# A two-layer graph network on one core: two more blocks split into high and low parts, and a reordered sixth row

**Profiler page.** One profiled execution on the slowest core, in us unless ns is written; L12 is line 12 of the kernel. 1 busy time (PEld: TensorE's weight loads), 2 busy tenths in 40 slices (PEclk: granted clock), 3 DMA queues, 4 the chain that ended last, 5 costly groups with the idle time before them and its releaser, 6 DMA issues.

```text
span 473.0 us, 4941 instructions
## 1 busy us (share of the span) xinstructions
PE 439.5 (93%) x1724; PEld 285.4 (60%) x1724; DVE 357.9 (76%) x546; ACT 239.1 (51%) x314; POOL 39.2 (8%) x46
## 2 busy tenths in 40 slices
PE   4688999999999968999999999899999999999994
PEld 0022434443465544657786677678788888888873
DVE  0020437979699595979667879899999998999793
ACT  1000000003427026735457678868979788888871
POOL 1010101010200200011001110100011010101011
PEclk9559599999999989999999999999999999999999
DMA  8999999899994999999877877899999999997001
GB/s 338 418 417 418 421 420 419 325 427 391 423 411 155 386 422 381 398 422 422 362 256 290 323 283 292 339 335 353 364 379 374 398 362 406 359 412 279 22 1 45
DMA packets 24648, 161.43 MB, mean 341 GB/s; under 512 B 2864, under 2 KB 3376, under 8 KB 5552
## 3 DMA queue, kind: packets, MB, share of 16 engines
q1 hardware_dynamic: 23472, 159.15, 84.5%
q10 hardware_dynamic: 1152, 1.97, 1.1%
HBM read 159.01 MB, written 2.10 MB: 341 GB/s over the span
## 4 chain that ended last, share of the span: by engine, by line
PE 65%; DMA 13%; DVE 11%; SPq 5%; issue 3%; ACT 2%; POOL 0%; DVEq 0%; ACTq 0%; POOLq 0%
PE bank L859 21%; PE bank L875 13%; PE bank L877 13%; PE bank L876 13%; DMA blocks<-adj_in 7%; DVE low_blocks L591 5%; DMA blocks<-rows_in 5%; SPq L360 3%; DVE work L584 3%; PE bank L929 2%; PE bank L892 1%; PE bank L917 1%; ACT hi_a L431 1%; DVE low_early L591 1%; SPq L375 0%
## 5 line engine op out<-in xcount | busy, mean ns | idle before, releaser
L591 DVE TENSOR_TENSOR low_blocks<-blocks,hi_a 128x1024 fp32r<-128x1024 f32 x164 | 194.9, 1216 | 21.3 <-ACT hi_a L431 21.0
L431 ACT ACTIVATE hi_a<-blocks 128x1024 fp32r<-128x1024 f32 x164 | 164.5, 1051 | 37.9 <-PE bank L877 32.3
L875 PE MATMUL bank<-hi_a,hi_x 128*128 128x512 f32 x256 | 103.1, 403 | 2.3 <-DVE low_blocks L591 2.3
L876 PE MATMUL bank<-low_blocks,hi_x 128*128 128x512 f32 x256 | 99.7, 390 | 0.0
L877 PE MATMUL bank<-hi_a,lo_x 128*128 128x512 f32 x256 | 99.7, 390 | 0.0
L859 PE MATMUL bank<-blocks,scaled 128*128 128x512 f32 x200 | 91.1, 610 | 0.0
L859 PEld LDWEIGHTS bank<-blocks,scaled 128*128 128x128 f32 x200 | 38.8, 196 | 45.9 <-issue 45.2
L584 DVE TENSOR_TENSOR work<-work,blocks 128x2048 f32<-128x2048 f32 x23 | 52.6, 2288 | 7.2 <-DMA blocks<-adj_in 6.5
L875 PEld LDWEIGHTS bank<-hi_a,hi_x 128*128 128x128 f32 x256 | 48.1, 188 | 16.4 <-DVE low_blocks L591 5.9
L876 PEld LDWEIGHTS bank<-low_blocks,hi_x 128*128 128x128 f32 x256 | 48.1, 188 | 10.1 <-issue 1.0
L877 PEld LDWEIGHTS bank<-hi_a,lo_x 128*128 128x128 f32 x256 | 48.1, 188 | 10.1
(11 more groups left out here) (101 smaller groups left out, 381.5 us busy)
## 6 DMA issues: line engine op xcount, KB each, us to landing
blocks<-adj_in SPq DMA_DIRECT2D x120, 1024.0 KB, 5.7
early_blocks<-adj_in SPq DMA_DIRECT2D x12, 1024.0 KB, 16.3
staging_blocks<-adj_in SPq DMA_DIRECT2D x5, 1024.0 KB, 10.9
blocks<-rows_in SPq DMA_DIRECT2D x5, 1024.0 KB, 7.4
late_y_blocks<-adj_in SPq DMA_DIRECT2D x4, 1024.0 KB, 6.2
feat<-x_in SPq DMA_DIRECT2D x8, 256.0 KB, 13.1
out<-work ACTq DMA_DIRECT2D x7, 256.0 KB, 3.4
late_y_blocks<-rows_in SPq DMA_DIRECT2D x1, 1024.0 KB, 15.7
```

The costliest lines, as they stand in the source:

```text
L431: nc.scalar.activation(hi_a[:, half % NHI, :], slot_of(u.load.slot)[:, h * HALF:(h + 1) * HALF], ACT.Copy).then_inc(hi_ready, 1)
L591: nc.vector.tensor_tensor(low_of(u.load.slot)[:, here], slot_of(u.load.slot)[:, here], hi_a[:, half % NHI, :].bitcast(f32), ALU.subtract). ...
L875: nc.tensor.matmul(dst[:, :], hf, ha, start=start and kk == 0, stop=False)
L876: nc.tensor.matmul(dst[:, :], hf, la, start=False, stop=False)
```

**Old kernel.**

- time, median of 3 runs: 476.42 us (473.76 to 481.33)
- the profiled execution's own time: 474.81 us
- its span: 473.0 us, mean granted clock 0.962
- PE busy: 439.5 us (93%)
- DVE busy: 357.9 us (76%)
- ACT busy: 239.1 us (51%)
- DMA: 161.43 MB, mean 341 GB/s
- chain that ended last: PE 65%, DMA 13%, DVE 11%, SPq 5%, issue 3%, ACT 2%

**Task.**

```python
# x: 4096 x 128, adj: 4096 x 4096, float32
A_hat = A + eye                                    # layer 0
deg = sum(A_hat, axis=1)
d = where(deg > 0, rsqrt(deg), 0)
out = (d[:, None] * A_hat * d[None, :]) @ X
x = layernorm(x + out @ W.T + b)
scale = 1 / (sum(adj, axis=1) + beta)              # layer 1
agg = adj @ x + beta[:, None] * x
x = layernorm(x + scale[:, None] * agg @ kernel + bias)
```

**Modification.** Blocks (2,7) and (3,7), whole before, are split. Their y parts are made in place: the high part in the memory of `work` (the tile in which the degrees are added, done by then), the low part over `scaled`. In row 6 the loads of the blocks needed again, (5,1) and (5,0), go behind four of the row's blocks instead of two; (5,5)'s low part is made ahead of the add of the load at place 2 instead of behind an add; and every chunk is summed one use later on ScalarE (`ROWS_BEHIND`).

```diff
-ROWS_BEHIND = 5
+ROWS_BEHIND = 6
+SPLIT_LAST = (2, 3)
...
-        self.whole = layer == 0 and (J < WHOLE or (J, I) in LATE_WHOLE)
+        self.whole = layer == 0 and (J < WHOLE and not (J in SPLIT_LAST and I == LAST) or (J, I) in LATE_WHOLE)
...
-        out.append(row[:2] + again + row[2:])
+        first = 2 if t <= WHOLE + 1 else 4
+        out.append(row[:first] + again + row[first:])
...
+    early_halves = 2 + 2 * max(u.index for u in stages[LAST] if not u.whole and u.J < WHOLE)
...
+        with nc.sbuf_tensor("scaled_low", [P, WHOLE, T * F], f32r) as scaled_low:
+            pass
         with nc.sbuf_tensor("scaled", [P, WHOLE, T * F], f32) as scaled:
...
+        with nc.sbuf_tensor("work_high", [P, WHOLE, T * F], f32r) as work_high:
+            pass
         work = sb("work", [P, BLOCK])
...
+            def split_early(J):
+
+                vec.wait_ge(whole_used, kept_until(J))
+                nc.vector.tensor_copy(work_high[:, J, :], scaled[:, J, :]).then_inc(early_high, 1)
+                vec.wait_ge(early_high, SPLIT_LAST.index(J) + 1)
+                nc.vector.tensor_tensor(scaled_low[:, J, :], scaled[:, J, :], work_high[:, J, :].bitcast(f32),
+                                        ALU.subtract).then_inc(early_ready, 1)
...
                 if I < WHOLE:
                     vec.wait_ge(whole_used, early_whole)
+                    vec.wait_ge(half_used, early_halves)
...
                     if l.degree_pos is not None:
+                        if t == FROM_ROWS - 1 and n == 2:
+                            for u in pending[:1]:
+                                lo_use(u, 0)
+                                lo_use(u, 1)
+                            pending = pending[1:]
                         degree(l)
...
+                if u.J in SPLIT_LAST:
+                    split_early(u.J)
                 if not u.whole:
                     lo_use(u, 0)
                     lo_use(u, 1)
...
+                elif u.J < WHOLE:
+                    pe.wait_ge(early_ready, SPLIT_LAST.index(u.J) + 1)
+                    block_split(u, bank[u.I], work_high[:, u.J, :], scaled_low[:, u.J, :], opens(u.I), False)
```

More of the change, by code:

```diff
@@ L274, in two_gnn_layers @@
         clamped_ready, dinv_ready = sem("clamped_ready"), sem("dinv_ready")
+        early_high, early_ready = sem("early_high"), sem("early_ready")
         scaled_ready, y_ready = sem("scaled_ready"), sem("y_ready")
```

**Estimate beforehand.** It took transfers and VectorE to bound row 6, and TensorE, running without gaps, row 7. The sum was 476.4 - 0.7 (row 7) - 4.7 (row 6) = 471.0 us, range 465.0 to 476.5.

**After the run.** Run time went up by 0.53%.

The changed kernel takes 478.75 us (median of 11 runs, 477.35 to 479.37) against 476.94 us (median of 11 runs, 473.76 to 481.33): a ratio of 1.0053 with a 95% interval of 1.0029 to 1.0077. It is slower by half a per cent, clear of the noise.

What follows compares the result with a forecast made beforehand.

Steps and rivals of the forecast that it cites:

- Splitting (2,7) and (3,7) takes 1.4 us off TensorE, half of it given back: Row 7 on TensorE: two blocks at 2.73 us each instead of 3.43 save 1.4 us, 0.7 us of it given back.
- The 7 us that the splits add on VectorE fit into its idle time: Row 7 on VectorE: about 7 us of added work fits, with 3.65 us idle and elsewhere a few microseconds' lead over TensorE.
- (5,5)'s low part goes into VectorE's idle time, and TensorE's wait of 4.28 us closes: Row 6: the low part fills VectorE's 4.26 us wait for a transfer, so TensorE's 4.28 us gap could close.
- The chunks one use later free VectorE from its 5.31 us wait on ScalarE, and TensorE's 1.77 us with it: Row 6: ScalarE's high part no longer stands behind a chunk's sum, ending VectorE's 5.31 us wait and TensorE's 1.77 us.
- Of 6.05 us of gaps on TensorE in row 6, 4.7 us come out, since transfers and adds bind next: Row 6 on TensorE: 6.05 us of gaps could close, about 4.7 us counted, with transfers and VectorE's remaining adds binding next.

**Why the prediction was wrong.**

The forecast was 471.0 us, 5.4 us under the 476.4 us that it started from; measured were 478.75 us against 476.94 us, slower by 0.53% (interval 0.29% to 0.77%).

Some words first. Block (J, I) takes the features of rows J into the result of rows I. For a *split* block ScalarE makes a high part, VectorE a low part from it, and TensorE twelve matmuls from both; a *whole* block goes through TensorE as it is. A *chunk* is a piece of row 7's adjacency that ScalarE sums for the degrees. The *fold* is VectorE's last step of the degree adds of row 6; TensorE's *row sums* of row 6 need it.

**The main cause.** Making (5,5)'s low part earlier moved every later low part of row 6 one add forward in VectorE's order. (4,6)'s low part now stands ahead of the last two degree adds, and it needs a high part that ScalarE makes only behind the sum of the last chunk of row 6, which starts at 189.16 us, when the chunk has landed. The chunk came no later than in the kernel before (its sum started at 189.69 us there); what changed is what stands behind it. VectorE waited 5.77 us there, and TensorE 5.36 us for the fold. The row sums started 2.30 us later than in the trace before (203.94 against 201.64 us), and TensorE then ran at a granted clock of 0.52 from 204 to 210 us, so that from their start to row 7 it took 6.44 us instead of 3.73. With that one chunk summed behind (4,6)'s high part, and all else as changed, the kernel took 472.08 us; with (5,5)'s low part put back behind the add instead, 476.46 us. The first run shows that the wait on the chunk is what cost the time, the second that the early low part is what made it cost so much: with it put back VectorE still waited 4.64 us for (4,6)'s high part, but the row sums waited only 1.93 us.

Point by point:

- *Splitting (2,7) and (3,7) takes 1.4 us off TensorE, half of it given back.* Held. From (0,7) to the first wait in layer 1 the kernel before took 99.60 us, the changed one 98.52 us, and the kernel with the splits alone 98.73 us: 1.08 and 0.87 us, against 0.7 forecast. With row 6 changed and the blocks left whole it took 99.92 us. Whole runs cannot tell that much: with the splits alone the kernel took 476.57 us, 1.0005 of before (0.9967 to 1.0043). A whole block took 3.43 us on TensorE, and the twelve matmuls of a split one 2.73 us. The Trainium skill's page "FP8 and Floating Point Precision" (section "TensorE Precision Notes") has true FP32 take four passes through the array. By that, as an estimate, the four matmuls of a whole block are 16 passes; the trace agrees, with 3.43 / 16 = 0.21 us a pass, close to the 0.23 us of one of the twelve.
- *The 7 us that the splits add on VectorE fit into its idle time.* Held: VectorE's busy time rose by 6.3 us, from 357.9 to 364.2, and row 7 got shorter, not longer. Its waits of 3.65 and 3.12 us in row 7 shrank: its longest wait for a high part between 205 and 245 us is now 1.67 us. ScalarE makes the high parts of the two blocks (busy time 239.1 to 243.4 us), for which the forecast had no term; no wait on TensorE in row 7 came of it.
- *(5,5)'s low part goes into VectorE's idle time, and TensorE's wait of 4.28 us closes.* The wait closed, but the step put at nothing what it does to the low parts behind. TensorE waits 2.12 us at the next such place, (5,2), whose high part stands behind the sum of row 6's first chunk, and 5.36 us at the row sums. With (5,5)'s low part back in its old place TensorE waited 1.47 us for it and the kernel was 2.3 us faster (476.46 against 478.75 us).
- *The chunks one use later free VectorE from its 5.31 us wait on ScalarE, and TensorE's 1.77 us with it.* This is the step that failed. (5,0)'s low part was freed (VectorE waits 0.40 us for it), but (4,6)'s high part still stood behind the last chunk. With the later chunks and the new loads, and (5,5)'s low part in its old place, VectorE's wait had only moved to (4,6), 4.64 us; in the changed kernel, where VectorE comes to that low part one add earlier, it was 5.77 us. I had looked at which waits would close, and not at what the new order would ask of ScalarE next.
- *Of 6.05 us of gaps on TensorE in row 6, 4.7 us come out, since transfers and adds bind next.* Wrong in sign. The gaps of 4.28 and 1.77 us went, and gaps of 2.12 and 5.36 us came. The adds did not bind because VectorE was full; they stood behind an instruction that waited. Without that one wait, with the last chunk summed later, the kernel is 0.86% faster than before (interval 0.53% to 1.19%), about 4.1 us. That is most of the 5.4 us forecast, though not by the gaps that the forecast counted: in that trace TensorE still waited 4.47 us in row 6, at (5,2), for a high part behind the first chunk.

By the Trainium skill's page "PSUM — Partial Sum Buffer" (section "Engine vs sequencer instructions") the queues of ScalarE, VectorE and GpSimdE are strictly first in, first out, so that an instruction which waits holds up the ones behind it. The traces agree: in the changed kernel the degree add behind (4,6)'s low part ran at 194.42 us, when the low part had waited until 192.14 us, and with the chunk moved the same pair ran at 189.48 and 187.20 us.

Not settled: how much the later chunks and the new order of loads are worth by themselves. With both, the splits and the old place of (5,5)'s low part the kernel took 0.9978 of before (0.9954 to 1.0003), which does not tell them from nothing. Nor is it known what (5,5)'s early low part is worth once the last chunk is out of its way, as no run moved the chunk and put the low part back.

**What to carry to other kernels.**

When an instruction is moved forward on an engine that runs in order, write down the new order and check for each wait behind it when its releaser comes; the same count of waits in other places can hold up more. Look above all at waits that pass through a third engine: here a degree add that itself waited for no transfer stood behind a low part on VectorE, that behind a high part, and that behind a chunk's sum on ScalarE which waited for a transfer. A wait that is freed at one place can come back at the next instruction that needs the same engine. Move the instruction that waits for the transfer behind the ones that others wait for (6.7 us here), before moving the waiting ones about.

**What the runs showed of the hardware.**

A wait on TensorE was often paid twice: in the wait itself, and in the clock behind it. In the table by stretches of the changed kernel the wait of 2.12 us that ended at 178.22 us is followed by this row:

```profile
178.00:182.00 4.00, 3.79 (x11) 0.62 1.01 426
```

The granted clock was 0.62 there, most of the stretch at the lower of the two levels (1.2 and 2.4 GHz), and after the wait of 5.36 us that ended at 203.94 us it was 0.52, nearly all of it at the lower level. A matmul step that takes 0.23 us took 0.43 us meanwhile. The kernel before paid so in row 6 only behind its wait of 4.28 us that ended at 170.25 us, and not behind the one of 1.77 us that ended at 189.07 us:

```profile
170.00:174.00 4.00, 3.75 (x10) 0.57 1.01 422
...
186.00:198.00 12.00, 10.23 (x31) 1.00 0.99 389
```

With (5,5)'s low part put back, a wait of 1.93 us that ended at 200.78 us, with the row sums (1.05 us) behind it, was followed by a clock of 0.80 from 204 to 210 us. The forecast saw that the matmul behind the wait of 4.28 us was slower (0.59 against 0.47 us), but its sum had the waits alone and no term for the clock.
